# Squares summed before their column sum, one convolution run over four banks, 1/std spread by transposes, and router products from fp16 halves

### What does this kernel compute?

```python
for x of shape (8, 512, 256), c of shape (8, 256):
sa, ca, ga, sb, cb, gb = (silu(c) @ wmod) in six parts; |ga|, |gb| at least 0.25
# mixer, on h = layernorm(x) * (1 + ca) + sa
h, gate = split(h @ in_proj_w.T, 512); gate = silu(gate)
conv = grouped causal conv (4 taps, 8 groups) of h, + conv_b
r = conv * gate
hn = layernorm(r) * ln_g + ln_b                  # over 512 channels
m = silu(hn @ fc_w.T + fc_b) @ cproj_w.T + cproj_b
x = x + ga * ((m + r) @ out_w.T)
# mixture of experts, on t = layernorm(x) * (1 + cb) + sb
logits = t @ Wr.T + br                           # 8 experts
top_v, top_i = top_k(logits, 2); w = softmax(top_v)
t2 = sum over the two experts of w * (relu(t @ W1[e].T + b1[e]) @ W2[e].T + b2[e])
x = x + gb * (layernorm(t + t2) * gamma + beta)
```

### What does the change do?

The squares of the four channel tiles are added on VectorE and column-summed as one tile. The convolution writes four banks (4 to 7) in one run; fc of the first pair follows it, then the turn of the next batch, both moments and the rest of fc. 1/std is spread by transposes of a broadcast column. The router's weights and inputs are split in fp16 halves. The lists of ScalarE and VectorE are put in a new order, the output projection uses banks 7, 0, 1, 0, and waits follow the new banks. The diff is cut; left out are the semaphores' names, the waits of the projections, of out_proj and of turn_h2 that follow the banks, and the final stage's view of gate_sb.

```diff
@@ tiles and banks @@
+        router_hl = sb("router_hl", [P, 2, KD, NE], F16)
-        gate_sb = sb("gate_sb", [P, 2, SEQ])
+        gate_sb = sb("gate_sb", [P, KI, SEQ])
-        diag = sb("diag", [P, SUB, P])
-        h2T = sb("h2T", [P, KD, SEQ])
+        h2T = sb("h2T", [P, 2, KD, SEQ], F16)
-        H_BANK, G_BANK, OUT_BANK = (0, 1, 2, 0), (1, 2, 1, 2), (0, 1, 2, 0)
+        H_BANK, G_BANK, OUT_BANK = (0, 1, 2, 0), (1, 2, 1, 2), (7, 0, 1, 0)
@@ ScalarE, the order of a stage (gate now writes gate_sb[:, c, :] and no longer waits for r_done) @@
                 if route:
-                    xn2_norm(i - 2)
+                    xn2_norm(i - 2, 0)
+                if mid:
+                    silu_u(i - 1, 0)
                 if front:
                     h_hi(i, 2)
                 if mid:
-                    silu_u(i - 1)
+                    silu_u(i - 1, 1)
+                    s_hi(i - 1)
+                if route:
+                    xn2_norm(i - 2, 1)
                 if front:
                     h_hi(i, 3)
-                if mid:
-                    s_hi(i - 1)
-                if front:
                     gate(i, 0)
                     gate(i, 1)
                 if pre:
...
-                        act.activation(h2T[:, k, :], bank[6 + k][:, :], ACT.Copy).then_inc(S["h2T_done"], 1)
-                if front:
-                    r_hi(i, 0)
-                    r_hi(i, 1)
+                        act.activation(h2T[:, 0, k, :], bank[6 + k][:, :], ACT.Copy).then_inc(S["h2T_hi"], 1)
+                if front:
                     gate(i, 2)
                     gate(i, 3)
-                    square(i, 0)
-                    square(i, 1)
                 if route:
                     b = i - 2
                     act.wait_ge(S["mask_done"], b + 1)
...
                 if front:
+                    r_hi(i, 0)
+                    r_hi(i, 1)
+                    square(i, 0)
+                    square(i, 1)
                     r_hi(i, 2)
                     r_hi(i, 3)
                     square(i, 2)
@@ VectorE @@
-            def diagonals(b):
-
-                for j in range(SUB):
-                    ins = dve.tensor_scalar(diag[:, j, :], ident[:, :], rstd[:, LNI + j:LNI + j + 1], None, ALU.mult)
-                ins.then_inc(S["diag_done"], 1)
+            def sq_add(b, c):
+                dve.wait_ge(S["sq_done"], b * KI + c + 1)
+                if c > 1:
+                    dve.wait_ge(S["sq_sum"], b * (KI - 1) + c - 1)
+                dve.tensor_tensor(sq[:, 0, :], sq[:, 0, :], sq[:, c, :], ALU.add).then_inc(S["sq_sum"], 1)
 
...
             def r_tile(b, c):
                 dve.wait_ge(S["conv_ps"], b * PAIRS + c // 2 + 1)
                 dve.wait_ge(S["gate_done"], b * KI + c + 1)
-                dve.scalar_tensor_tensor(out=r_sb[:, c, :], in0=bank[4 + c % 2][:, :], scalar=cb16[:, c:c + 1],
-                                         in1=gate_sb[:, c % 2, :], op0=ALU.add, op1=ALU.mult).then_inc(S["r_done"], 1)
+                dve.scalar_tensor_tensor(out=r_sb[:, c, :], in0=bank[4 + c][:, :], scalar=cb16[:, c:c + 1],
+                                         in1=gate_sb[:, c, :], op0=ALU.add, op1=ALU.mult).then_inc(S["r_done"], 1)
 
...
+            def h2T_lo(b):
+                for k in range(KD):
+                    dve.wait_ge(S["h2T_hi"], b * KD + k + 1)
+                    dve.tensor_tensor(h2T[:, 1, k, :], bank[6 + k][:, :], h2T[:, 0, k, :], ALU.subtract)\
+                        .then_inc(S["h2T_lo"], 1)
+
...
                 if front:
                     h_lo(i, 2)
-                    h_lo(i, 3)
                 if mid:
                     s_lo(i - 1, 0)
                     s_lo(i - 1, 1)
+                if front:
+                    h_lo(i, 3)
                 if route and not mid:
                     h2_last(i - 2)
                 if pre2:
...
                     o_tile(i - 1, 0)
                     o_tile(i - 1, 1)
                     ln2_stats(i - 1, 0)
+                if route:
+                    h2T_lo(i - 2)
+                if mid:
                     o_tile(i - 1, 2)
+                    ln2_stats(i - 1, 1)
                 if route:
                     top2(i - 2)
                 if mid:
                     o_tile(i - 1, 3)
-                    for j in range(1, SUB):
-                        ln2_stats(i - 1, j)
+                    ln2_stats(i - 1, 2)
+                    ln2_stats(i - 1, 3)
                     ln2_aggr(i - 1)
-                if front:
-                    r_tile(i, 0)
-                    r_tile(i, 1)
-                elif mid:
+                if mid and not front:
                     chain(i)
                 if route:
                     slots(i - 2)
                 if front:
+                    r_tile(i, 0)
+                    r_tile(i, 1)
                     r_lo(i, 0)
                     r_lo(i, 1)
+                    sq_add(i, 1)
                     r_tile(i, 2)
                     r_tile(i, 3)
                     r_lo(i, 2)
                     r_lo(i, 3)
                 if isinstance(i, int) and i == 0:
                     mixer_weights_lo()
+                if front:
+                    sq_add(i, 2)
+                    sq_add(i, 3)
                 if pre:
                     xT_lo(i + 1)
                 if front:
                     lni_moments(i)
                     chain(i)
-                    diagonals(i)
                 if isinstance(i, int) and i == 2:
                     w_split(0)
 
...
+            dve.tensor_scalar(router_hl[:, 0, :, :], router_w[:, :, :], WS, None, ALU.mult).then_inc(S["router_hi"], 1)
+            dve.wait_ge(S["router_hi"], 1)
+            dve.scalar_tensor_tensor(out=router_hl[:, 1, :, :], in0=router_w[:, :, :], scalar=WS,
+                                     in1=router_hl[:, 0, :, :], op0=ALU.mult, op1=ALU.subtract)\
+                .then_inc(S["router_lo"], 1)
...
             def turn_x(b):
                 for k in range(KD):
-                    if isinstance(b, int) and b == 1:
-                        pe.wait_ge(S["xT_f32"], KD)
-                    elif isinstance(b, int) and b == 2:
-                        pe.wait_ge(S["bc_done"], 1)
-                    elif not (isinstance(b, int) and b == 0):
-                        pe.wait_ge(S["h2T_done"], (b - 3) * KD + k + 1)
+                    if not (isinstance(b, int) and b == 0):
+                        pe.wait_ge(S["r_done"], (b - 1) * KI + 3 + k)
...
             def conv(b, p):
 
                 wait_alone(pe, S["h_lo"], b * KI + 2 * p + 2)
-                if p == 1:
-                    wait_alone(pe, S["r_done"], b * KI + 2)
-                elif not (isinstance(b, int) and b == 0):
+                if p == 0 and not (isinstance(b, int) and b == 0):
                     wait_alone(pe, S["u_scaled"], b * KD)
+                if p == 1 and isinstance(b, int) and b == 1:
+                    wait_alone(pe, S["bc_done"], 1)
+                    wait_alone(pe, S["t_done"], 1)
                 passes = [(t, w, h) for t in range(TAPS) for w, h in ((0, 0), (0, 1), (1, 0))]
                 for n, (t, w, h) in enumerate(passes):
                     for s in range(2):
                         for g in range(2):
                             rows = slice(g * G, (g + 1) * G)
                             at = ((p * 2 + s) * TAPS + t) * G
-                            mm = pe.matmul(bank[4 + g][s * G:(s + 1) * G, :], conv_w[rows, w, at:at + G],
+                            mm = pe.matmul(bank[4 + 2 * p + g][s * G:(s + 1) * G, :], conv_w[rows, w, at:at + G],
                                            hT[rows, h, 2 * p + s, t:t + SEQ],
                                            start=n == 0, stop=n == len(passes) - 1)
                 mm.then_inc(S["conv_ps"], 1)
 
-            def moments(b, p):
-
-                pe.wait_ge(S["r_lo"], b * KI + 2 * p + 2)
-                pe.wait_ge(S["sq_done"], b * KI + 2 * p + 2)
-                if p == 0 and not (isinstance(b, int) and b < 2):
+            def moments(b):
+
+                pe.wait_ge(S["r_lo"], (b + 1) * KI)
+                if not (isinstance(b, int) and b < 2):
                     pe.wait_ge(S["slots_done"], b - 1)
-                if p == 0:
-                    pe.matmul(bank[3][:, ST:ST + 2 * SUB], ones16[:, :], before[:, 0:1].to_broadcast([P, 2 * SUB]),
-                              start=True, stop=False)
-                for c in range(2 * p, 2 * p + 2):
+                pe.matmul(bank[3][:, ST:ST + 2 * SUB], ones16[:, :], before[:, 0:1].to_broadcast([P, 2 * SUB]),
+                          start=True, stop=False)
+                for c in range(KI):
                     for j in range(SUB):
                         t = slice(j * P, (j + 1) * P)
                         for h in range(2):
                             pe.matmul(bank[3][:, ST + j:ST + j + 1], rT[:, h, c, t], ones16[:, 0:1],
```

(104 more changed lines are left out.)

### What did one profiled run look like?

How to read it: one execution, slowest core, us unless ns; L and a number is a source line. 1 busy time by engine, 2 the same in 40 slices (tenths; PEclk the granted TensorE clock), 3 DMA queues, 4 the chain that set the end, 5 groups by cost and what they waited for, 6 DMA issues and landing times.

```text
span 915.2 us, 18707 instructions
## 1 busy us (share of the span) xinstructions
PE 766.1 (84%) x6532; PEld 585.9 (64%) x6532; DVE 509.8 (56%) x1248; ACT 350.1 (38%) x694; POOL 392.2 (43%) x482
## 2 busy tenths in 40 slices
PE   6469999889999999964079979999999999999900
PEld 3136556555656575644068868988888999889800
DVE  5443556666556554535445675555775555755554
ACT  4132453546253633221133443333453333533343
POOL 1200112536262635354606545555555555555521
PEclk9777999899989999977579999999999999999955
DMA  8330407453424333131925373223553323333388
GB/s 276 81 68 1 85 15 200 129 147 71 109 70 109 84 86 93 55 82 58 271 47 136 66 200 58 46 46 50 136 139 51 51 47 46 47 47 52 86 233 145
DMA packets 76908, 87.43 MB, mean 96 GB/s; under 512 B 16168, under 2 KB 67640, under 8 KB 76736
## 3 DMA queue, kind: packets, MB, share of 16 engines
q1 hardware_dynamic: 48576, 45.44, 18.4%
q0 software_dynamic: 19104, 26.75, 17.6%
q10 hardware_dynamic: 9184, 14.68, 4.9%
HBM read 53.45 MB, written 37.59 MB: 99 GB/s over the span
## 4 chain that ended last, share of the span: by engine, by line
PE 69%; DVE 11%; DMA 7%; ACT 4%; issue 4%; SPq 2%; POOL 1%; ACTq 0%; DVEq 0%; POOLq 0%
PE bank L279 18%; PE bank L280 17%; PE bank L281 17%; PE bank L1302 5%; PE bank L1324 3%; DMA front_pool<-in_x 2%; DVE weight_pool L1044 2%; DMA moe_sum<-y_w,idcur 2%; PE bank L1514 2%; PE bank L1393 1%; DVE sT L898 1%; DMA weight_pool<-in_W2T 1%; ACT xn L644 1%; DVE fin_st L1206 1%; DMA xm<-expert_lists 1%
## 5 line engine op out<-in xcount | busy, mean ns | idle before, releaser
L751 ACT ACTIVATE r_sb<-bank,b1c 128x256 f32<-128x256 f32 x288 | 119.2, 472 | 236.3 <-PE bank L281 236.3
L558 POOL DMA_INDIRECT moe_sum<-y_w,idcur x72 | 118.0, 1639 | 167.6 <-DVE y_w L1196 148.1
L279 PE MATMUL bank<-xmT,weight_pool 128*128 128x256 f16 x400 | 110.5, 276 | 1.6 <-DVE xmT L1168 1.6
L280 PE MATMUL bank<-xmT,weight_pool 128*128 128x256 f16 x400 | 110.4, 276 | 0.0
L281 PE MATMUL bank<-xmT,weight_pool 128*128 128x256 f16 x400 | 110.4, 276 | 0.0
L279 PE MATMUL bank<-weight_pool,rT 128*128 128x256 f16 x400 | 109.1, 273 | 0.1
L281 PE MATMUL bank<-weight_pool,rT 128*128 128x256 f16 x400 | 109.0, 273 | 0.0
L280 PE MATMUL bank<-weight_pool,rT 128*128 128x256 f16 x400 | 109.0, 273 | 0.0
L1185 DVE TENSOR_TENSOR rT<-r_sb,rT 128x512 f16<-128x512 f32 x144 | 100.4, 697 | 5.0
L1183 DVE CAST rT<-r_sb 128x512 f16<-128x512 f32 x144 | 62.9, 437 | 61.4 <-ACT r_sb L751 58.3
L461 POOL TENSOR_TENSOR x<-tmp,front_pool 128x256 f32<-128x256 f32 x32 | 23.0, 725 | 153.9 <-DVE tmp L908 153.9
(11 more groups left out here) (252 smaller groups left out, 1878.2 us busy)
## 6 DMA issues: line engine op xcount, KB each, us to landing
xm<-expert_lists SPq DMA_DIRECT2D x37, 256.0 KB, 3.0
front_pool<-in_x SPq DMA_DIRECT2D x16, 512.0 KB, 3.6
weight_pool<-in_W1T ACTq DMA_DIRECT2D x7, 1024.0 KB, 5.1
weight_pool<-in_W2T ACTq DMA_DIRECT2D x7, 1024.0 KB, 9.1
out_x<-modulation_rows SPq DMA_DIRECT2D x8, 512.0 KB, 10.4
out_x<-x POOLq DMA_DIRECT2D x8, 512.0 KB, 6.1
moe_sum<-h2x SPq DMA_DIRECT2D x7, 512.0 KB, 4.7
expert_lists<-filler SPq DMA_DIRECT2D x8, 264.0 KB, 2.4
```

Of the source, the lines that this page charges most:

```text
L279: pe.matmul(ps, sh, mh, start=first, stop=False)
L280: pe.matmul(ps, sh, ml, start=False, stop=False)
L558: pool.indirect_dma_start(out=moe_acc, out_offset=bass.IndirectOffsetOnAxis(ap=idcur[:, j:j + 1], axis=0), in_=y_w[:, j, :], in_offset=Non ...
L751: act.activation(hf[:, c, :], bank[c // 2][:, (c % 2) * T:(c % 2 + 1) * T], ACT.Relu, bias=b1c[:, e * KF + c:e * KF + c + 1], scale=1 / WS)\
```

### How fast was the old version?

| what | value |
|---|---|
| median of 3 runs | 919.64 us |
| profiled execution, its own time | 916.91 us |
| its span | 915.2 us |
| mean granted TensorE clock | 0.91 |
| TensorE matmul busy | 766.1 us, 84% |
| VectorE busy | 509.8 us, 56% |
| ScalarE busy | 350.1 us, 38% |
| GpSimd busy | 392.2 us, 43% |
| TensorE in the chain that ended last | 69% |

### What happened to the run time?

New time over old: 0.9765, so faster.

The changed kernel took 898.32 us (median of 4 runs, 897.13 to 898.54), against 919.77 us for the kernel before (4 runs). The ratio is 0.9765, with a 95% interval of 0.9749 to 0.9782: 21.5 us faster, where 48 us had been forecast, and 7 us above the top of the range.

A forecast was written before the change was run, and what follows sets the result against it. TensorE was taken to set the pace in the mixer stages: 2.9 + 1.7 + 1.1 + 0.5 + 1.3 - 0.9 = 6.6 us a stage, 53 us over eight, taken as 48. Forecast 872 us, range 856 to 891.

The forecast's parts named there:

- what the new order adds: Mixer stages: fc waits for products and splits behind the convolution, the moments for the squares' sum; charged 0.9 us a stage.
- Squares added before their column sum: TensorE's column sums of squares: 16 fp32 instructions twice become 8 for one summed tile, saving 2.9 us a stage.
- The slow clock in fc: fc behind one-column products: one stretch instead of two removes one of two slow episodes, saving 1.7 us a stage.
- Router products from fp16 halves: Router on TensorE: 16 fp32 weight loads of 1.86 us become 24 fp16 ones of 0.7, saving 1.1 us a stage.
- The spread by transposes: Spread of 1/std on TensorE: 4 transposes replace 8 instructions of 1.05 us, saving 0.5 us a stage.
- The wait for the activated tile: TensorE's output projection: earlier activation and splits take about 1.3 of the 2.2 us wait in each stage.
- The case that was named for the other side: Mixer stages: longer VectorE chain behind the convolution makes TensorE wait about 7 us; kernel near 925 us; slower 0.03.

### Why was the prediction right in direction and wrong in size?

The kernel got faster, 919.77 to 898.32 us, but by 21.5 us and not by the forecast 48. The forecast summed five savings and one charge to 6.6 us a stage.

**The step that failed: what the new order adds.** It charged 0.9 us a stage, for fc behind the convolution and for the sum of squares. Those waits were sized well (0.3 and 0.4 us in most stages). But the output tiles moved to other banks, the first of them to bank 7, into which the turn of the routed rows writes, and so that turn got a wait for the first output tile. The forecast had no term for it. VectorE's list has the statistics of the batch after next ahead of that tile, and they wait for a transfer that is issued only in that stage: VectorE stood 6.5 us at it in the stage looked at, and TensorE 4.3 to 5.4 us at the turn in four stages, 19.6 us in all. **This is the main cause of the shortfall.** With VectorE's statistics moved behind the last output tile, and nothing else changed, the kernel took 869.2 us (0.9483 of the kernel before, against 0.9765), that is 26 to 29 us less. Most of it came in the four stages with the turn (183.5 to 157.1 us); about 5 us came in the stage ahead of them, where the projection of the last output tile had waited 1.9 us behind the same statistics. The same move in the old kernel did nothing (1.0012, 0.998 to 1.0044), and the new wait alone, put into the old kernel, cost it about 19 us (1.0206, 1.0128 to 1.0284). That 869 us is close to the forecast 872 does not confirm every term, since one of them was far off, as the next steps show.

**The clock made it dearer.** The turn after such a wait took 1.97 us in place of 1.04, and the output projection behind it began with matmuls 0.21 us apart, not 0.11: TensorE had fallen to its 1.2 GHz level while it stood. With the waits gone, stages of 43.8 us at a granted clock of 0.92 took 37.5 us at 1.00, which is 6.3 us for a wait of 5.4. The Trainium skill, page "TensorE: Matmul & The Clock Gate", section "HAM oscillation — how this bites in real kernels", tells of this loss behind waits for data; the trace agrees, with the 1.97 us.

**Squares added before their column sum: right, and the main cause of the gain.** 2.9 us a stage was read off the old rows. With the four tiles column-summed apart again the kernel took 919.4 us, 21 us more, as much as the whole gain. The instructions took 3.6 us instead of 0.9, which is 2.7 us in each of eight stages, and the second half of fc was slow in eight stages of eight instead of four, so a part of the 21 us is the clock.

**The slow clock in fc: right direction, wrong size.** The forecast read one stage, in which both halves of fc took over 4 us instead of 2.75, and took one of two slow halves off in each of eight stages, 13.6 us. Over the whole old trace 9 of 16 halves were slow, and in the changed one 5. Four times about 1.65 us are 6.6 us, half of the term. The first half of fc, which lost the column sums ahead of it, was slow in four stages before and in one after, the first stage, where it followed a wait of 3.3 us; the second half, which kept them, in five and in four. The count also moved with edits that leave fc alone, to 3 with fp32 router products and to 2 with 1/std spread by a diagonal, so the 6.6 us are those of two traces and no fixed price.

**Router products from fp16 halves: right.** 1.1 us a stage was forecast, and the products took 0.75 us in place of 1.85; with the fp32 products back the kernel took 905.8 us, 7.5 us more. The 24 products start 0.02 to 0.03 us apart. The Trainium skill, the same page, section "Wait — 56ns, not 53.3ns?", gives about 25 ns as the least distance of small matmuls; the trace agrees.

**The spread by transposes: right for the instructions, not settled for the kernel.** 0.5 us a stage was forecast; the next matmul starts 0.44 us behind the first transpose, where it started 0.89 us behind the first product. With the product of ones and a diagonal back the kernel took 901.0 us, 2.7 us more, with three fewer slow halves of fc and with 4.5 us of waits for the diagonals. Its interval (0.9762 to 0.9883) overlaps that of the changed kernel.

**The wait for the activated tile: right.** 1.3 us a stage was taken for it; it fell from 2.2 to about 0.4 us in the six middle stages and from 6.7 to 5.3 in the last, about 12 us where the term had 10. No run took it back alone.

**What stays open.** The kernel with VectorE's statistics late is 50 us faster than the old one by the medians; if the prices add up, which was not tried, about 21 are the squares, 7.5 the router, 3 the spread. How the other 18 or so divide between the single convolution run, the earlier activation and the slow halves of fc (9 in the old kernel, 3 here) was not separated. The start is 7 us shorter; there the second convolution pair had waited 4.2 us, but a later wait for weights grew from 4.0 to 7.8 us, so the cause is not shown.

**The case that was named for the other side** was about 7 us a stage of waits behind the convolution. Those were under 1 us in most stages. By the forecast's own terms its price is 928 us (7 us in eight stages on top of 872), a little above the stated 925. The wait that came lay in another place of the stage, and a list of the new semaphore waits, each held against VectorE's order, would have found it.

### What carries over to other kernels?

When buffers are reassigned, write down each new wait of the engine that sets the pace, and for each the whole list that the releasing engine has ahead of the release, its waits for transfers included; a stand that cost next to nothing before becomes costly by one wait. Put work that waits for a transfer behind whatever the pacing engine needs next: here a move of one call was worth more than the whole change. Count how often a slow clock comes over the whole trace before multiplying it by the stages, since one stage showed two of two where the kernel had 9 of 16.

### What did the runs show of the hardware?

- In the kernel with the squares column-summed apart 32 fp32 instructions of one column took 3.6 us to the next start, 0.11 us each, while 32 fp16 ones of the same shape took 0.8 us (262.58 to 263.38 us). A sum on VectorE of 0.69 us replaces 8 of the first, 0.9 us on TensorE.
- With the squares apart the clock fell in the second half of fc in all eight stages after 4.4 us of one-column products (32 fp16, 32 fp32), though TensorE was busy throughout. In the changed kernel it did in four of eight, where the products and the wait of 0.4 us among them took about 2.3 us. In the old kernel two stretches of about 2.2 us a stage left 9 of 16 halves slow. So the same order of work gave the slow clock in some stages and not in others.
- The number of slow halves differed between variants that leave fc alone: 5 of 16 in the changed kernel, 3 with fp32 router products, 2 with 1/std spread by ones times a diagonal. A small difference between two such kernels can be that.
